# Graph network on one core: 36 matmuls of constant ones behind each group's sums in the linear passes

**Profiler page.** How to read it: one execution, slowest core, us unless ns; L and a number is a source line. 1 busy time by engine, 2 the same in 40 slices (tenths; PEclk the granted TensorE clock), 3 DMA queues, 4 the chain that set the end, 5 groups by cost and what they waited for, 6 DMA issues and landing times. The chain is left out here.

```text
span 22778.7 us, 203912 instructions
## 1 busy us (share of the span) xinstructions
PE 10803.3 (47%) x49207; PEld 9445.4 (41%) x49208; DVE 9429.9 (41%) x14828; ACT 2073.2 (9%) x3825; POOL 16397.8 (72%) x16724
## 2 busy tenths in 40 slices
PE   3323434577777777566653334333333333333333
PEld 1111222466666666566653333333333323333333
DVE  5555556677767777522222223222222222222222
ACT  0000001233323333100010001000000000000000
POOL 6777777777757777577757774777577767776776
PEclk6555556555555555555565555555555555555555
DMA  1000113333323333211111111111111111111111
GB/s 25 2 2 29 67 66 113 108 105 105 104 88 102 104 103 104 58 28 28 28 25 28 28 28 24 28 28 28 25 28 28 28 30 28 28 26 27 28 28 30
DMA packets 803025, 1093.35 MB, mean 48 GB/s; under 512 B 449066, under 2 KB 529390, under 8 KB 742884
## 3 DMA queue, kind: packets, MB, share of 16 engines
q0 software_dynamic: 528384, 511.86, 11.4%
q1 hardware_dynamic: 274404, 579.20, 7.3%
HBM read 877.63 MB, written 212.42 MB: 48 GB/s over the span
## 5 line engine op out<-in xcount | busy, mean ns | idle before, releaser
L532 POOL DMA_INDIRECT rows<-table_lin,pay x9984 | 9444.1, 946 | 3917.3 <-issue 3917.3
L805 PE MATMUL pair<-rows,onehot 128*128 128x64 f32 x19968 | 4729.5, 425 | 7682.5 <-DMA rows<-table_lin,pay 7682.5
L805 PEld LDWEIGHTS pair<-rows,onehot 128*128 128x128 f32 x19968 | 4475.9, 333 | 7734.8 <-issue 7734.8
L1658 DVE TENSOR_TENSOR acc<-acc,pair 128x1024 f32 x832 | 1016.0, 1221 | 9524.0 <-PE pair L805 7849.4
L532 POOL DMA_INDIRECT rows<-table_hyp,pay x3328 | 3445.7, 1035 | 1121.8 <-issue 984.3
L512 POOL DMA_INDIRECT payload_src<-rows x1600 | 1555.2, 972 | 583.6 <-issue 583.6
L512 POOL DMA_INDIRECT payload_dst<-rows x1600 | 1560.4, 975 | 498.9 <-issue 486.9
L745 PE MATMUL pair<-tab,sel_t 128*128 x6656 | 1527.9, 403 | 814.6 <-ACT sel_t L1006 347.4
L745 PEld LDWEIGHTS pair<-tab,sel_t 128*128 128x128 f32 x6656 | 1338.7, 299 | 1089.0 <-issue 1089.0
L1644 DVE TENSOR_TENSOR onehot<-pay,pair 128x4096 f32<-128x4096 int32 x312 | 1379.3, 4421 | 151.1 <-issue 151.1
L601 PE MATMUL pair<-onehot,notbefore 125*125 125x490 bf16 x640 | 408.9, 639 | 1618.3 <-DVE rows L1298 1618.3
(11 more groups left out here) (321 smaller groups left out, 12552.0 us busy)
## 6 DMA issues: line engine op xcount, KB each, us to landing
onehot<-head_hots SPq DMA_DIRECT2D x208, 1024.0 KB, 4.9
rows<-table_lin,pay POOLq DMA_INDIRECT x9984, 2.4
rel<-rel_rows SPq DMA_DIRECT2D x52, 1072.0 KB
xs<-rel_rows SPq DMA_DIRECT2D x52, 1072.0 KB, 5.3
head_hots<-msg SPq DMA_DIRECT2D x52, 1024.0 KB, 4.0
head_hots<-onehot SPq DMA_DIRECT2D x52, 1024.0 KB
rows<-table_hyp,pay POOLq DMA_INDIRECT x3328
rel_rows<-rel SPq DMA_DIRECT2D x26, 1072.0 KB
```

What stands on the lines that cost most here:

```text
L532: pool.indirect_dma_start(out=rows[:, h, t, 0:width], out_offset=None, in_=table[:, :], in_offset=bass.IndirectOffsetOnAxis(ap=pay[:, h, t ...
L805: last = nc.tensor.matmul(sums[:, bass.ds(column(block_, first), D)], onehot[:, h, t, :], rows[:, h, t, 0:D], start=False, stop=False, ski ...
L1658: V.tensor_tensor(flat_acc[:, at], flat_acc[:, at], ps_half[u], ALU.add)
```

**Starting point.**

| | before |
|---|---|
| time, median of 3 | 22776.54 us |
| profiled execution: its time / its span | 22780.47 us / 22778.7 us |
| POOL busy | 16397.8 us (72%) |
| PE busy (matmul) | 10803.3 us (47%) |
| DVE busy | 9429.9 us (41%) |
| L532 gathers from table_lin, 9,984 of them | 9444.1 us, 946 ns each, 3917.3 us idle before them, put down to issue |
| L805 matmuls of the sums, 19,968 records | 4729.5 us, 425 ns each, 7682.5 us idle before them, put down to the gathers |
| mean granted TensorE clock | 0.537 of full speed |

**Computes.**

```python
# layer 1, twice: linear in the gathered rows, then a GRU cell
messages = m_input @ msg_W[t].T + msg_b[t]
agg = jax.ops.segment_sum(messages, row, num_segments=x.shape[0])
x = _gru_cell(agg, x, gru_Wih[t], gru_bih[t], gru_Whh[t], gru_bhh[t])
# layers 2 and 3, twice each
agg = jax.ops.segment_sum(h[src], dst, num_segments=N) * inv_deg
return agg @ W_l + b_l + h @ W_r
# after every layer
x = _layernorm(x + layer(x), axis=-1)
```

**Change tried.** Behind the sums of every group of a linear pass TensorE now issues 36 matmuls. Each multiplies a 128x128 bf16 matrix of ones with 512 columns of ones, and writes bank 2 or 3 in turn, which nothing reads in a linear pass. No engine waits for these matmuls by a semaphore; TensorE runs them in order, so they stand ahead of its next instruction, the barrier at the end of a pass included. At the start of pass 2 TensorE first waits until ScalarE has copied the layer's weights out of banks 2 and 3.

```diff
+BUSY = 36
@@ sum_rows
                             last = nc.tensor.matmul(ps_weight[:, bass.ds(block_, 1)], onehot[:, h, t, :], rows[:, h, t, D:D + 1],
                                                     start=False, stop=False, skip_group_check=True)
                     last.then_inc(scattered, 1)
+                for k in range(BUSY):
+                    nc.tensor.matmul(bank[2 + k % 2], ones_bf[:, :], ones_bf[:, :].unsqueeze(1).to_broadcast([P, 4, P]),
+                                     start=True, stop=True)
@@ run_pass
                     if m == 2:
+                        pe.wait_ge(weights_kept, 4)
                         nc.tensor.matmul(ps_weight, zeros_bf[0:1, :], ones_bf[0:1, 0:NB], start=True, stop=False, skip_group_check=True)
```

**Effect.** The kernel now needs 0.86% more time.

The changed kernel takes 22976.56 us (median, 22972.36 to 22981.95) against 22780.71 us for the kernel before in the same series: a ratio of 1.0086, 95% interval 1.0075 to 1.0097. It is 196 us slower. The prediction was 22812 us.

What follows compares the result with a forecast made beforehand. The prediction took GpSimd's gathers, 40 us a group, to bound the linear passes. Later barriers at six pass ends (41 us) less faster transposes (6 us) gave +35 us, 22812 us, 8 times in 10 between 22780 and 22855.

Steps and rivals of the forecast that it cites:

- the linear passes (2 to 7) are bound by GpSimd's gathers: Linear passes: GpSimd issues a gather every 1.24 us, 40 us per group of 32; TensorE stands idle for 26 us.
- The size of the fill: Behind each group's sums: 9 of the 36 added matmuls run slow and 27 fast, about 10 us.
- Neither exceeds the gathers' 40 us, so no period grows: Linear passes: burst and added matmuls take 24 us, in pass 2 37.4 us, within 40 us, so no group takes longer.
- the last fill of each pass delays the barrier by 6.9 us: Pass ends: TensorE reaches the barrier 10 us behind its sums, 6.9 us later than before; 41 us over six passes.
- four node stages begin with transposes at full clock: Starts of four node stages: some 1.6 us off their first 3.4 us, 6 us saved in all.
- TensorE would idle 16 us before a burst in passes 3 to 7: Between added matmuls and next burst: TensorE idles 16 us again, so that burst was expected at half clock.
- a slow case: Added matmuls stay at half clock: 12.3 us a pass end, 74 us; pass 2's period 42.8 us, 140 us more.

**Why the prediction was wrong.**

The main cause of the outcome: in pass 2, the pass with the weight column, the added matmuls make TensorE the bound. One group's sums (27.3 us), the 36 added matmuls, here called the fill (10.1 us), and a gap of 5.9 us make about 43.3 us, over the 40 us of a group's gathers. In the gap TensorE loads the next group's 32 block numbers and two first blocks into registers. The four loads take 8.67 us, of which about 3.7 us lie beside the end of the fill, and 0.9 us pass from the last load to the next sums. The pass's gathers took 151 us longer and its end 25 us longer, 176 of the 192 us by which the profiled executions differ. With the fill in pass 2 alone the kernel took 22952.65 us, ratio 1.0073 (1.0056 to 1.0089); with the fill in the five other passes alone 22819.6 us, ratio 1.0014; with all fills kept but two of the four register loads of pass 2 left out (the second half's sums then go to the first half's blocks) 22817.32 us, ratio 1.0012. The kernel before took 22791.41 us beside these three.

- That the linear passes (2 to 7) are bound by GpSimd's gathers: right for passes 3 to 7, whose gathers took 10403.4 us before and 10403.6 us after. Right for pass 2 only as long as nothing was added.
- The size of the fill: right. It was forecast at about 10 us, with the clock rising after 4 us; in pass 2 the 36 matmuls took 9.2 to 10.8 us, 10.06 us on average, with the granted clock rising from 0.50 to 1.00 between 2.5 and 5.8 us after their start.
- "Burst and fill take ... in pass 2 ... 37.4 us. Neither exceeds the gathers' 40 us, so no period grows": this step failed. The two terms were right, 27.3 us for the burst (one group's sums) and 10.1 us for the fill, but the sum left out the register loads that TensorE makes between a fill and the next burst: a third term of 5.9 us, and a period of 43.3 us on average. The prediction read TensorE's 12.6 us of idle time in pass 2 as slack, since it ended with the landing of the rows. The code has both halves' registers loaded ahead of the burst, and the trace of the kernel before shows these loads too, the most of them in that idle time: 3.79 us for 16 registers and 0.29 us for one, twice a group. Of 12.6 us only about 7 were free, and the fill wanted 10.
- The Trainium skill, page "DMA: Bandwidth & Descriptors", section "Latency and other measured facts", puts a floor of about 600 ns under a `tensor_load`. The trace calls the register loads TENSOR_LOAD. Those of one register took 0.29 us, under that floor, and those of 16 registers 3.79 us, and the measurement decides. Four at the floor would be an estimated 2.4 us; the four took 8.67 us.
- That the last fill of each pass delays the barrier by 6.9 us: about right. Behind passes 5 and 7, where no TensorE work follows, the ends grew by 5.4 and 6.7 us. Behind pass 2 it was 24.8 us, since TensorE also came to the last group 17.2 us late. The ends behind passes 3, 4 and 6 changed by -2.0, +4.5 and +2.5 us. Such small terms are not settled: with no fill in pass 3 its end took 204.6 us in one execution and 207.4 us in another.
- That four node stages begin with transposes at full clock and so give back 1.6 us each: right in part. Behind pass 2 the first ones did get faster (7 transposes in 0.96 us in place of 1.73 us), but the clock had fallen by the second block, whose first 7 took 1.72 us in place of 0.95 us, which hands the gain back. Behind passes 3, 4 and 6 the transposes of the first two blocks took 3.9, 2.5 and 2.7 us in place of 6.4, 3.5 and 3.5 us.
- That TensorE would idle 16 us before a burst in passes 3 to 7, and run the burst at half clock: right (16.3 and 16.9 us before two bursts of pass 4, and a granted clock of 0.50 in them).
- The forecast also named a slow case, in which the fill stays at half clock, pass 2's period is 42.8 us and the pass loses 140 us. The size came close to the measured 43.3 us and 151 us by luck, for the reason was another: the clock rose within each fill, and the register loads made up the difference.

**What to carry to other kernels.**

Before work is put into an engine's idle time, subtract from that time what the engine's own instruction stream does in it without being counted as busy, here register loads. What ended an idle time names only what came last; the loads stand in the view by source line, with their durations. A slack read from idle time alone is an upper bound. Size the filler for the tightest pass, not for the typical one: with 24 matmuls in place of 36 in pass 2 the loss inside that pass was gone. Nothing was gained either, since a faster TensorE shortens nothing while the gathers set the period: that kernel took 22820.04 us against 22791.41 us for the kernel before beside it.

**What the runs showed of the hardware.**

- Loading TensorE's registers from SBUF costs by the register: 0.29 us for one, 0.99 us for four (passes 0 and 1) and 3.79 us for 16, about 0.23 us for each further one. TensorE begins such loads while matmuls issued before them are unfinished, here 17 to 19 of the 512-column ones. Four loads, 34 registers and 8.67 us, left the array idle for 5.6 to 6.1 us behind 36 matmuls; with two loads, 17 registers and 4.26 us, the gap was as short as 1.84 us.
- The bursts of fp32 sums never raised the granted clock: in the kernel before it was 0.50, 1.2 GHz, from the first group to the last of each of the six passes, and in the changed kernel for the whole 27 us of a burst in pass 2, which the profile shows as busy throughout. A burst that began at 1.00, 2.4 GHz, because a fill had ended 2.5 us before, fell to 0.50 within 4 us while it was running. The Trainium skill, page "TensorE: Matmul & The Clock Gate", Part 1, says that "the default state is throttled, and activity releases the throttle"; the fills bear that out, these bursts do not, and the measurement decides.
- The clock was still 1.00 after the last matmul of a fill and fell to 0.50 within the next 3.2 to 5.3 us (36 matmuls). What would happen to the time of the node stages with the clock kept at full up to their start was not tried.
